# A graph network of five layers on one core: two light groups share one turn, wide dense sums, another attribute chain and another layer end

## What was changed

**One group with its bank in a register.** The plan gets two more rows of numbers, `bank_m` and `edges_m`. The loop that ran `group(1, 5)` now runs `group(to, edges)`: the group's chunks are added once, with one set of one-hots, whose base is chosen by the plan, into bank 1 or 5, whichever PE reads from the plan.

**Wide matmuls.** `dense_sums` multiplies 512 and 256 columns into all of bank 5 and starts with `start=True`; the zeroing of bank 5 goes. In layer 0 the groups use the same widths. Edge sums of layer 0 now go to bank 7 (first tile) and bank 4 (the other two), each zeroed and closed by small matmuls; therefore PE waits in layer 0 for the take of tile 3i−1 ahead of the shared group.

**Attribute chain.** The five operations become two multiplications, two subtractions and one subtraction, with two waits.

**Last tile.** One group, `turn(47)` and the mixing stand ahead of the loop of groups.

**Layer ends.** ACT scales and rounds the high part out of PSUM itself, two instructions a pair; DVE subtracts it from the scaled PSUM values in one operation a tile (`rest`), and rounds the middle part (`middle`), which ACT did.

```diff
-            link(dve.tensor_copy(share_scale[:], dinv[:]))
-            link(dve.tensor_tensor(triples(share_scale[:], 2), triples(share_scale[:], 2), light[:], ALU.mult))
+            dve.tensor_scalar(bank_m, heavy, 4.0, 1.0, ALU.mult, ALU.add)
+            dve.tensor_scalar(edges_m, heavy, float(AP3), None, ALU.mult)
...
     def high(p):
-        act.wait_ge(row_taken, l * NPAIR + p + 5)
-        act.activation(high_parts[:, p * 2:p * 2 + w, 0:D], row_rest[:, p % 4, 0:w, :], ACT.Copy).then_inc(rows_hi, 1)
+        act.wait_ge(row_turned, l * NPAIR + p + 1)
+        for u in range(w):
+            t = p * 2 + u
+            last = act.activation(high_parts[:, t, 0:D], bank[:, 4 + p % 4, u * D:(u + 1) * D], ACT.Copy,
+                                  scale=dinv[:, t:t + 1])
+        last.then_inc(rows_hi, 1)
...
-        then(1, dve.tensor_tensor(attr_rest[:, 0, :, :], attr_got[:, ds(at, K), :], scale, ALU.mult))
-        then(2, dve.tensor_copy(attr_part(0), attr_rest[:, 0, :, :]))
-        then(3, dve.tensor_tensor(attr_rest[:, 1, :, :], attr_rest[:, 0, :, :], attr_part(0), ALU.subtract))
-        then(4, dve.tensor_copy(attr_part(1), attr_rest[:, 1, :, :]))
+        scaled(attr_rest[:, 0, :, :]).then_inc(attr_v, 1)
+        scaled(attr_part(0)).then_inc(attr_v, 1)
+        made(2)
+        for to in (attr_rest[:, 1, :, :], attr_part(1)):
+            dve.tensor_tensor(to, attr_rest[:, 0, :, :], attr_part(0), ALU.subtract).then_inc(attr_v, 1)
+        made(4)
         ins = dve.tensor_tensor(attr_part(2), attr_rest[:, 1, :, :], attr_part(1), ALU.subtract)
...
-        ones(base_b2[:, ds(i, 1)], base_c[:, ds(i, 1)])
+        ones(base_m[:, ds(i, 1)])
...
-    def whole(p):
-        dve.tensor_tensor(row_rest[:, p % 4, 0:w, :], turned_pair(p, w), dinv_pair, ALU.mult).then_inc(row_taken, 1)
-    def rest(p):
-        dve.tensor_tensor(row_rest[:, p % 4, 0:w, :], row_rest[:, p % 4, 0:w, :], high_parts[..., 0:D], ALU.subtract)
+    def rest(p):
+        for u in range(w):
+            last = dve.scalar_tensor_tensor(row_rest[:, p % 4, u, :], here[:, u, :], dinv[:, t:t + 1],
+                                            high_parts[:, t, 0:D], ALU.mult, ALU.subtract)
+        last.then_inc(row_taken, 1)
+    def middle(p):
+        dve.tensor_copy(high_parts[:, p * 2:p * 2 + w, D:2 * D], row_rest[:, p % 4, 0:w, :]).then_inc(rows_mid, 1)
...
-            for n in range(PARTS):
-                mm = pe.matmul(bank[:, 5, 0:D], dense_in_sb[:, u * P:(u + 1) * P], here, start=False, ...)
+            pe.matmul(bank[:, 5, 0:2 * D], dense_in_sb[:, u * P:(u + 1) * P], high_parts[:, u, :], start=u == 0, stop=False)
+            mm = pe.matmul(bank[:, 5, D:2 * D], dense_in_sb[:, u * P:(u + 1) * P], low_parts[:, u, :], start=False, ...)
...
-        pe.wait_ge(sum_taken, l * NT + i * 3 + 1)
-        group(0, 1)
-        pe.wait_ge(sum_taken, l * NT + i * 3 + 2)
-        zeroed(5)
+        pe.wait_ge(sum_taken, l * NT + i * 3 + (2 if first else 1))
+        edges_zero(4, 2 * AP3)
+        group(0, bank[:, 7, 0:AP3], True)
+        pe.wait_ge(sum_taken, l * NT + i * 3 + 2)
...
+        to = pe.value_load(plan_h[:, ds(i + 6 * NU, 1)], min_val=1, max_val=5)
         with pe.Fori(0, n):
-            group(1, 5)
+            group(to, edges)
```

More of the change, by code:

```diff
@@ L759, in _ @@
                 chosen(base_b[:], triples(neg_base[:], 1), follows)
-                chosen(base_b2[:], triples(neg_base[:], 1), light[:])
-                chosen(base_c[:], triples(neg_base[:], 2), heavy)
+                link(dve.tensor_tensor(base_m[:], triples(neg_base[:], 2), triples(neg_base[:], 1), ALU.subtract))
+                link(dve.tensor_tensor(base_m[:], base_m[:], heavy, ALU.mult))
+                link(dve.tensor_tensor(base_m[:], base_m[:], triples(neg_base[:], 1), ALU.add))
                 groups(n_2, triples(last_c, 1), start_2)
@@ L1405, in layer @@
                         return
[L1406 removed]
+                    rest(0)
                     for p in range(NPAIR):
                         if p + 1 < NPAIR:
[L1409 to L1410 removed]
+                            rest(p + 1)
+                        middle(p)
                 m = [plan_links[0]]
@@ new lines, in group, with add @@
+                        from_here = pe.snap(got_at, min_val=0, max_val=(R - 1) * K * (GW if first else HW))
+                        rows_here, wide = (got0_flat, GW) if first else (got_flat, HW)
+                        def add(b, edges, ones, j, start, stop):
+                            to = tile(bank, b)
+                            pe.matmul(to, ones, rows_here[:, ds(from_here + j * wide, 2 * D)], start=start, stop=False)
+                            mm = pe.matmul(to[:, D:2 * D], ones, rows_here[:, ds(from_here + (j * wide + 2 * D), D)],
+                                           start=False, stop=stop)
+                            if first:
+                                mm = pe.matmul(edges, ones, rows_here[:, ds(from_here + (j * wide + W0), AP3)], start=False,
+                                               stop=stop)
+                            return mm
@@ L1517, in wide_group @@
+                        for j in range(K):
+                            mm = add(b, edges, hot_flat[:, ds(at + j * P, P)], j, False, shared and j == K - 1)
+                            if shared:
                                 if j == K - 1:
                                     mm.then_inc(sum_done, 1)
-                                mm = add(hot_2_flat[:, ds(at + j * P, P)], bank[:, 1, 0:D], bank[:, 1, D:WA], j == 0, False)
-                            if second == 5:
-                                mm = add(hot_2_flat[:, ds(at + j * P, P)], bank[:, 5, D:2 * D], bank[:, 7, 0:AP3], False,
-                                         False)
```

193 lines of the change are left out of this document (71 added, 122 removed).

## What the kernel has to compute

```python
msg = norm[:, None] * (h[row] + edge_fea)          # 106250 edges, sorted by target, norm = dinv[row] * dinv[col]
agg = jax.ops.segment_sum(msg, col, num_segments=n)
h = jax.nn.relu(jnp.concatenate([h, agg], axis=1) @ mlp_w[l] + mlp_b[l])
mu, var = h.mean(axis=0), h.var(axis=0)
h = (h - mu) * jax.lax.rsqrt(var + BN_EPS) * bn_g[l] + bn_b[l]     # and a relu, but for the last layer
```

## The kernel as it stood

| what | value |
|---|---|
| median of three runs | 6418.19 us |
| the profiled execution's own time | 6421.36 us |
| its span | 6419.7 us |
| busy shares of PE, PEld, DVE, ACT, POOL | 78, 56, 38, 15, 57% |
| main stretch of layer 0 (sixteen triples) | 917.5 us |
| main stretches of layers 1 to 4 | 763.1, 761.0, 763.5, 754.4 us |

### Its profile

The page is one execution under the profiler, slowest core; times in us unless marked ns, Lnnn a source line. Parts: engine busy times, 40 slices in busy tenths (PEclk is TensorE's granted clock), DMA queues, the critical chain, the costliest instruction groups (busy, mean ns, idle before and its releaser), DMA issues. The chain is left out here.

```text
span 6419.7 us, 130978 instructions
## 1 busy us (share of the span) xinstructions
PE 4995.1 (78%) x31895; PEld 3623.5 (56%) x31896; DVE 2423.0 (38%) x7449; ACT 934.5 (15%) x2482; POOL 3689.4 (57%) x3615
## 2 busy tenths in 40 slices
PE   1402488888778988689896898868898777999998
PEld 0202366666545565456564665646565556888887
DVE  5734744444433333433334333343333431000012
ACT  1610000000200000300003000030000232222222
POOL 3888765656477776677775777757777323000014
PEclk9985588999789999799996999979999888999999
DMA  6263355555466665566665666656666541111113
GB/s 224 0 72 10 43 158 149 158 155 159 120 190 188 181 192 159 179 190 185 191 186 160 188 185 188 182 161 187 193 187 191 172 147 57 61 48 61 49 51 93
DMA packets 461898, 907.02 MB, mean 141 GB/s; under 512 B 157569, under 2 KB 284318, under 8 KB 449262
## 3 DMA queue, kind: packets, MB, share of 16 engines
q0 software_dynamic: 250192, 627.20, 36.1%
q1 hardware_dynamic: 157758, 147.03, 7.3%
q10 hardware_dynamic: 53856, 131.73, 6.2%
HBM read 779.74 MB, written 125.94 MB: 141 GB/s over the span
## 5 line engine op out<-in xcount | busy, mean ns | idle before, releaser
L1057 POOL DMA_INDIRECT sets<-rows,index x2960 | 2801.1, 946 | 1186.3 <-issue 858.5
L1584 PE MATMUL bank<-resid,arena 128*128 128x256 bf16 x7840 | 1318.6, 273 | 0.0
L1544 PE MATMUL bank<-sets,row_out 128*128 x2368 | 871.3, 399 | 423.1 <-SPq L1009 377.4
L1584 PE MATMUL bank<-sets,arena 128*128 128x256 bf16 x3920 | 1069.9, 273 | 0.0
L1245 DVE TENSOR_SCALAR row_out<-arena,neg_base 128x128 bf16 x2640 | 735.9, 337 | 608.3 <-issue 499.2
L1584 PEld LDWEIGHTS bank<-resid,arena 128*128 128x128 bf16 x7840 | 746.9, 98 | 193.8 <-issue 98.0
L1545 PE MATMUL bank<-sets,row_out 128*128 x2368 | 672.4, 284 | 0.0
L2057 PE MATMUL bank<-sets,arena 128*128 128x256 f32 x2480 | 644.6, 388 | 18.1 <-ACT arena L2073 14.2
L376 POOL DMA_INDIRECT dense<-one,sets x320 | 540.6, 1689 | 199.2 <-issue 96.7
L1544 PEld LDWEIGHTS bank<-sets,row_out 128*128 x2368 | 237.4, 100 | 730.9 <-issue 583.8
L1086 ACT ACTIVATE index<-arena x740 | 152.3, 206 | 3234.9 <-PE bank L1545 1451.3
(11 more groups left out here) (346 smaller groups left out, 5632.1 us busy)
## 6 DMA issues: line engine op xcount, KB each, us to landing
arena<-dense ACTq DMA_DIRECT2D x80, 1184.0 KB
sets<-rows,index POOLq DMA_INDIRECT x2960
arena<-dense ACTq DMA_DIRECT2D x81, 384.0 KB
rows<-resid SPq DMA_DIRECT2D x60, 512.0 KB, 3.0
expert_out<-arena SPq DMA_DIRECT2D x109, 256.0 KB, 3.1
dense<-feat_t SPq DMA_DIRECT2D x16, 1568.2 KB, 46.1
rows<-sets SPq DMA_DIRECT2D x60, 256.0 KB, 3.4
arena<-expert_in SPq DMA_DIRECT2D x54, 256.0 KB, 2.7
```

The lines of the kernel that those rows point to most:

```text
L1057: pool.indirect_dma_start(got0_words[:, j, 0:W0 // 2] if first else got[:, j, :], None, rows0 if first else rows, bass.IndirectOffsetOnAxi ...
L1544: pe.matmul(bank[:, b, 0:2 * D], ones, high, start=False, stop=False)
L1584: mm = pe.matmul(bank[:, 5, 0:D], dense_in_sb[:, u * P:(u + 1) * P], here, start=False, stop=u == NT - 1 and n == PARTS - 1)
```

## Measured

New time over old: 0.9897, so faster.

The changed kernel takes 6345.51 us (median of four runs, 6343.28 to 6348.47), the kernel before 6413.95 (four runs): a ratio of 0.9897, 95% interval 0.988 to 0.9914. Forecast were 6344 us. The profiled execution has a span of 6346.8 us, 72.9 less than before.

A forecast was written before the change was run, and what follows sets the result against it. POOL's gather queue plus index stalls bound layers 1 to 4, VectorE's chain then PE layer 0. Terms −40 − 6 − 12 + 0 − 16 = −74 on 6421.4 give 6347, 6344 us after 3.2 for the median; range 6295 to 6400.

The forecast's parts named there:

- Layer 0, triples, −40: Layer 0's sixteen triples: shorter chain, new take wait, no zeroing, fewer adds and small matmuls give −40 us, bounds −10 and −70.
- The chain, 0.51 for five groups: Layer 0's attribute chain on VectorE: 1.76 us becomes 1.25, 0.51 less for each of five groups, −2.55 a triple.
- The take, +1.62: Layer 0's shared group newly waits for the take of tile 3i−1, which costs PE +1.62 us a triple.
- Heavy group, −1.40, and small matmuls, +0.15: Layer 0, per triple: heavy group adds four times instead of eight, −1.40 us; three small edge-sum matmuls cost about +0.15.
- Layer 0, last tile, −6: Layer 0's last tile: mixings moved ahead of the loop cover most of VectorE's 10.33 us wait, −6 us, between −3 and −8.
- Layers 1 to 4, triples, −12: 64 triples of layers 1 to 4: zeroing gone, −20 us; five more long stalls from the clock, +8; bounds −60 and +47.
- two register loads stand behind a dense part: Before the heavy group, layers 1 to 4: ten dense tiles cover the loads; uncovered, some tenths of a microsecond, off the path.
- Layers 1 to 4, last tile, 0: Last tiles of layers 1 to 4: PE's work only changes its order, 0, within ±1 us a layer.
- Layer ends, −16: Four layer ends: a block of two pairs falls from 3.53 to 3.2 us, −16 us in all, bounds +24 and −40.
- The one on the layer ends: Rival: layer ends gain nothing or lose, VectorE's copy slowed beside POOL, +10 instead of −16, 6370 us; chance 0.15.
- The one on the vanishing stalls: Rival: in layers 1 to 4 all POOL stalls become short, −60 instead of −12, 6296 us; chance 0.08.
- The others: Rivals: clock falls in all or most triples (6425 us, 0.11); slower (6489, 0.06); heavy and light group off the path (6366).

The follow-up runs named there:

- run 4: Changed kernel with four times 512 and 256 columns of zeros added into bank 1 behind the group that is added once: 6385.72 us, ratio 0.9932.
- run 6: Changed kernel with the old attribute chain of five operations and four waits: 6415.6 us, ratio 0.9996.
- run 12: Kernel before with the new attribute chain alone: 6354.69 us, ratio 0.9911.
- run 11: Changed kernel with the once-added group's bank and edges constant instead of read from registers, the wait for the take kept: 6334.38 us, ratio 0.9878.
- run 5: Changed kernel without layer 0's gathered edge sums of third tiles, so the shared group no longer waits for the take of tile 3i−1: 6290.36 us, ratio 0.9807.
- run 7: Changed kernel with two 256-column matmuls in place of each 512-column one in layer 0's gathered groups: 6368.24 us, ratio 0.9928.
- run 3: Changed kernel with the last tile in the order of before (loop of groups, turn, group, mixing): 6363.05 us, ratio 0.9897.
- run 8: Changed kernel with the dense sums as three 256-column matmuls a tile, without the zeroing of bank 5: 6384.91 us, ratio 0.9947.
- run 10: Changed kernel with three 256-column dense matmuls a tile and the once-added group's bank and edges constant: 6339.01 us, ratio 0.9886.
- run 1: Changed kernel with the first late load of the dense matrix in layers 1 to 4 held until the previous layer's rows are stored: 6329.78 us, ratio 0.9852.
- run 2: Changed kernel with the layer ends of the kernel before: 6341.88 us, ratio 0.9866.

## Afterwards

### Why the prediction was right, step by step

**What bounds the kernel**: held. POOL's queue in layers 1 to 4 (run 4), VectorE's chain and then PE in layer 0 (runs 6 and 12).

**Layer 0, triples, −40, measured −46.** The sum came out, its terms did not: the chain was worth more than forecast, the take cost more and the heavy group gave less. That these cancel is luck. Its bounds do not follow from the terms named for them, which give −18 and −66 instead of −10 and −70; −46 lies within either.
- *The chain, 0.51 for five groups.* Its length was right (1.19 us for 1.25), its worth is 54 us alone and 67 within the changed kernel, not 41. The step counted VectorE's time alone. PE's waits fall by just that, 40.7 us, and its busy time by 13 more, with 4.6 us a triple less at the low clock (run 12); in the changed kernel the old chain also makes the turn wait (run 6).
- *The take, +1.62.* It does end 1.6 us behind the chain. The step that failed is the price: without it a triple is 2.85 us shorter (43 us in layer 0 after the registers' part, run 11). From run 11 to run 5, which differ in the take, PE stands 1.9 us less in that stretch and is busy 1.0 us less; the second part goes with the clock, low for 2.8 us less a triple in run 5 than in the changed kernel. The forecast said it would be wrong if the wait passed 2 us; PE's row says 3.36, but that counts part of the chain, which PE waited for before as well.
- *Heavy group, −1.40, and small matmuls, +0.15.* The group fell from 2.90 to 1.99 us, −0.9: the edge address from a register costs 0.5 of it (run 11). Here the text before the prediction has to be put right: with this data the group held edges of tile 3i+1 alone, and the second set of one-hots was empty. The count of adds, eight and then four, is as told.
- *Not in the sum:* the wide matmuls of the groups, 17 us (run 7), which the prediction priced only for the dense sums, as the same columns. The idle time ahead of the turn stood in the trace of before, 0.66 us a triple, as "issue".

**Layer 0, last tile, −6.** The order is worth 6.9 (run 3). The shorter chain, which paces its groups too, and the groups' wide matmuls were left out there (runs 6 and 7).

**Layers 1 to 4, triples, −12, measured −15.2.** Right in mechanism, with a size that the variation of these stretches leaves open: the heavy group's 1.3 us came back as waiting (run 4), the mean clocks stayed at 0.95 to 0.96. POOL's stalls show the path getting shorter. Of its idle times above 0.4 us, about one for each of the 64 triples before, 35 were short (0.91 us in the median) and 30 long (above 1.6, 2.45 in the median); afterwards 7 are short and 34 long, 2.04 in the median. So the short ones all but vanished, the long ones lost 0.41 where the zeroing's 0.31 were forecast, and four more are long, where five were forecast. No run takes the zeroing alone. By the rule of the Trainium skill on cold bursts (page "TensorE: Matmul & The Clock Gate", section "HAM oscillation — how this bites in real kernels") all stalls would have been long, +47. This trace does not bear it out in that strength: 34 are long, for 64 triples. The step "two register loads stand behind a dense part" holds, but only because the matmuls became fewer: with three a tile they show (run 8), with a constant bank they do not (run 10). So "nothing" for the wide dense sums was right for the columns and wrong for the issue. Run 8's 25 us in layers 1 to 4, where PE waits anyway, lie in POOL's stalls: 41 idle times are long there, of 2.48 us in the median. What lengthens them is open in part: the low clock lasted 88 to 100 us a layer there, 53 to 71 in the changed kernel, and no run separates its cause.

**Layers 1 to 4, last tile, 0.** Wrong by 2 to 3 us each in the mean, as run 3 shows. Within those 12.5 us two levels alternate (18.5 and 21), for which no run shows a reason.

**Layer ends, −16, measured +13.9.** The step that failed is the last one, that a shorter block shortens the layer end. A block of two pairs did fall, from 3.53 to 3.24 us, as forecast (3.2), but from POOL's first subtraction to the end of its last a layer end of layers 1 to 3 takes 39.4 us for 41.5, some 2 less instead of 4, and the first one starts 0.86 us later behind the coefficients. What followed was not looked at. ScalarE, whose own block is down to 2.84 us (3.02 estimated), is done earlier and issues the next layer's late load earlier, into the last row stores, and the first gather waits for those (run 1). Without it the ends gain 3.9 us on the kernel before (221.4 for 225.3), and 7 on run 2. The block's reason was wrong as well. The forecast had VectorE's sum of durations; the rows show copy and subtraction in turn, 1.16 + 0.46 us a pair. The Trainium skill, page "SBUF — State Buffer", section "Who interferes with whom", says that the loser blocks altogether. The rows agree, in that the copy ends 0.28 us after POOL each time and takes 0.42 where POOL is idle. No run here took that away. The prediction's reading that the trace of before shows a slowing of both and no full block goes too far: there VectorE's operations of 1.04 us end 0.55 us behind the POOL subtraction in which they start, each time, which a block would show as well. The rival that priced one behind the other at 3.94 a block had counted 0.61 for the copy and 1.36 for the subtraction; only 0.46 stand between two subtractions, the handover included, and these take 1.16.

**The rivals.** The one on the layer ends had the right sign, and more than its +10, mostly for a reason that it did not name. The one on the vanishing stalls came true by half: the short ones went, the long ones stayed. The others did not occur: the low clock lasted 247 us in the triples of layers 1 to 4, where it was 240.

### What to carry to other kernels

When an engine is made faster at the end of a stage, look for what it issues next: a bulk load that starts 4 us sooner can cost more than the stage gained. In a stretch that TensorE spends waiting for another engine, the other's microsecond can be worth more than one (54 us for 41 in run 12), since TensorE's clock can rise with it; price it by a run, not by the durations. The clock does not go with the waiting alone: in run 7 PE stands 8.3 us a triple in the stretch with the five groups, 8.8 in the changed kernel, and the clock is low in it for 4.6 us instead of 11.2. Reading registers ahead of a matmul was free here behind two matmuls a tile and not behind three (run 8), and an address from a register cost 0.5 us in a group of twelve matmuls all the same (run 11).

### What the runs showed of the hardware that was not expected

A copy from fp32 to bf16 on VectorE, 128x512 from and to SBUF, takes 0.42 us alone and 0.91 in the median when it starts within POOL's subtraction, which keeps its 1.16. A load of 1184 KB on one queue held back the completion of the last row stores on another: the last one, of 64 KB, landed 7.7 us after its issue instead of 3.0 to 3.2. The same edit, the attribute chain, was worth 54 us in one kernel and 67 in the other, with 65 and 173 us of low clock in layer 0 between its two forms (202 to 137, 375 to 202). In the stretch with the five groups both gave the same, 3.5 and 3.6 us a triple, so the amount of low clock alone does not tell what such an edit is worth.
